# A graph network's two aggregation stages: double-buffered single blocks, with row vectors spread over the partitions by TensorE

## The edit

Both aggregation stages go one block a turn, two buffers for each tile, with TensorE, VectorE and ScalarE handling block t in turn t and finishing block t−1, and SyncE storing block t−2. The marks `keep` come as one 2 KB row on one partition, and in the second layer so do the weights; TensorE multiplies a column of ones (`ones`, 1 x 128) by the row into the PSUM tile `pB`, from where VectorE reads it in the product and the scan. In the first layer the weights still come as a 256 KB broadcast.

```diff
--- before.py
+++ after.py
@@ -1533,115 +1533,135 @@
 def aggregate(nc, g, layer):
 
 
-    by = Cut(4)
-    H = by.H
+    line = Line(2, 4, 2)
     ctx = ExitStack()
     pre = f"g{layer}_"
-    ev = events(g, pre, "wt sc hT tr ro pq pe".split())
+    ev = events(g, pre, "bc wt sc hT tr ro pq pe".split())
     s_0 = g.sem(pre + "zero")
-    l_a, l_k, l_x, w_r, w_q = ([g.sem(f"{pre}{n}{h}") for h in range(H)] for n in ("la", "lk", "lx", "wr", "wq"))
+    l_a, l_k, l_x, w_r, w_q = ([g.sem(f"{pre}{n}{k}") for k in range(2)] for n in ("la", "lk", "lx", "wr", "wq"))
     with ctx:
-        sb, each_part, bank = by.allocators(nc, ctx, pre)
-        al, keep, wt, agg, hT = (each_part(n, [P, HW]) for n in ("al", "keep", "wt", "agg", "hT"))
-        rows = each_part("rows", [P, J, P])
+        sb = lambda n, s: ctx.enter_context(nc.sbuf_tensor(pre + n, s, F32))
+        two = lambda n, s: [sb(f"{n}{k}", s) for k in range(2)]
+        bank = lambda n, s: [ctx.enter_context(nc.psum_tensor(f"{pre}{n}{k}", s, F32)) for k in range(2)]
+        keep, wt, agg, hT = two("keep", [1, HW]), sb("wt", [P, HW]), two("agg", [P, HW]), two("hT", [P, HW])
+        al = two("al", [1 if layer else P, HW])
+        ones = sb("ones", [1, P])
+        rows = two("rows", [P, J, P])
         if layer:
-            x1 = each_part("x1", [P, J, P])
+            x1 = two("x1", [P, J, P])
         else:
-            pq = each_part("pq", [R_, HW])
-        pT, pQ = bank("pT"), bank("pQ")
+            pq = two("pq", [R_, HW])
+        pB, pT, pQ = bank("pB", [P, 2, HW]), bank("pT", [P, HW]), bank("pQ", [P, HW])
         table, first = (g.h_tab, 0) if layer == 0 else (g.tab, N)
         block = ctx.enter_context(nc.Block())
 
         @block.sync
         def _(sp):
-            def load(i, part):
-                for h in part:
-                    wait_alone(g, sp, ev.sc, by.before(i, h))
-                    sp.dma_start(al[h][:, :], by.row_part(g.alpha_s, i, h)).then_inc(l_a[h], 16)
-                    sp.dma_start(keep[h][:, :], by.row_part(g.keep_s, i, h)).then_inc(l_k[h], 16)
+            def turn(at):
+                b = at(0)
+                if b:
+                    s = b.slot(2)
+                    wait_alone(g, sp, ev.sc, b.back(2))
+                    alpha = g.alpha_s[b.span()].unsqueeze(0) if layer else b.row_part(g.alpha_s)
+                    sp.dma_start(al[s][:, :], alpha).then_inc(l_a[s], 16)
+                    sp.dma_start(keep[s][:, :], g.keep_s[b.span()].unsqueeze(0)).then_inc(l_k[s], 16)
                     if layer:
-                        wait_alone(g, sp, ev.ro, by.before(i, h))
-                        sp.dma_start(x1[h][:, :, :], by.edge_rows(g.tab, N, i, h)).then_inc(l_x[h], 16)
-
-            def store(i, part):
-                for h in part:
-                    wait_alone(g, sp, ev.ro, by.now(i, h))
-                    sp.dma_start(by.edge_rows(table, first, i, h), rows[h][:, :, :]).then_inc(w_r[h], 16)
+                        wait_alone(g, sp, ev.ro, b.back(2))
+                        sp.dma_start(x1[s][:, :, :], b.edge_rows(g.tab, N)).then_inc(l_x[s], 16)
+                d = at(2)
+                if d:
+                    s = d.slot(2)
+                    wait_alone(g, sp, ev.ro, d.now())
+                    sp.dma_start(d.edge_rows(table, first), rows[s][:, :, :]).then_inc(w_r[s], 16)
                     if not layer:
-                        wait_alone(g, sp, ev.pe, by.now(i, h))
-                        sp.dma_start(g.pq_s[:, by.span(i, h)], pq[h][:, :]).then_inc(w_q[h], 16)
-
-            by.sweep_ahead(sp, load, store)
-            for h in range(H):
-                sp.wait_ge(w_r[h], 16 * by.turns(h))
+                        wait_alone(g, sp, ev.pe, d.now())
+                        sp.dma_start(g.pq_s[:, d.span()], pq[s][:, :]).then_inc(w_q[s], 16)
+            line.sweep(sp, turn)
+            for k in range(2):
+                sp.wait_ge(w_r[k], 16 * len(range(k, line.COUNT, 2)))
                 if not layer:
-                    sp.wait_ge(w_q[h], 16 * by.turns(h))
+                    sp.wait_ge(w_q[k], 16 * len(range(k, line.COUNT, 2)))
 
         @block.vector
         def _(v):
-            by.credit(v, ev.wt, ev.sc)
-            v.memset(agg[H - 1][:, HW - 1:HW], 0.0).then_inc(s_0, 1)
-            v.wait_ge(s_0, 1)
+            line.credit(v, ev.wt, ev.sc)
             if layer:
-                by.credit(v, ev.ro)
-
-            def body(i, part):
-                for h in part:
-                    v.wait_ge(l_a[h], 16 * i + 16)
-                    v.tensor_tensor(wt[h][:, :], g.state.msg[:, by.span(i, h)], al[h][:, :], ALU.mult).then_inc(ev.wt, 1)
-                for h in part:
-                    v.wait_ge(ev.wt, by.now(i, h))
-                    v.wait_ge(l_k[h], 16 * i + 16)
-                    v.wait_ge(ev.hT, by.before(i, h))
-                    v.wait_ge(ev.sc, by.now(i, h) - 1)
-                    v.tensor_tensor_scan(agg[h][:, :], keep[h][:, :], wt[h][:, :], agg[h - 1][:, HW - 1:HW], ALU.mult, ALU.add).then_inc(ev.sc, 1)
-                if layer:
-                    for h in part:
-                        v.wait_ge(ev.tr, by.now(i, h))
-                        v.wait_ge(l_x[h], 16 * i + 16)
-                        v.wait_ge(w_r[h], 16 * i)
-                        v.tensor_tensor(rows[h][:, :, :], four(pT[h][:, :]), x1[h][:, :, :], ALU.add).then_inc(ev.ro, 1)
-
-            by.sweep(v, body)
+                line.credit(v, ev.ro)
+            v.memset(ones[:, :], 1.0).then_inc(s_0, 1)
+            v.memset(agg[1][:, HW - 1:HW], 0.0).then_inc(s_0, 1)
+            v.wait_ge(s_0, 2)
+
+            def turn(at):
+                b, d = at(0), at(1)
+                if b:
+                    s = b.slot(2)
+                    v.wait_ge(ev.bc, b.now())
+                    if not layer:
+                        v.wait_ge(l_a[s], 16 * b.uses(2) + 16)
+                    v.wait_ge(ev.sc, b.back(1))
+                    v.tensor_tensor(wt[:, :], g.state.msg[:, b.span()], pB[s][:, 0, :] if layer else al[s][:, :], ALU.mult).then_inc(ev.wt, 1)
+                    v.wait_ge(ev.wt, b.now())
+                    v.wait_ge(ev.hT, b.back(2))
+                    v.tensor_tensor_scan(agg[s][:, :], pB[s][:, 1, :], wt[:, :], agg[1 - s][:, HW - 1:HW], ALU.mult, ALU.add).then_inc(ev.sc, 1)
+                if d and layer:
+                    s = d.slot(2)
+                    v.wait_ge(ev.tr, d.now())
+                    v.wait_ge(l_x[s], 16 * d.uses(2) + 16)
+                    if d.k >= 2:
+                        v.wait_ge(w_r[s], 16 * d.uses(2))
+                    v.tensor_tensor(rows[s][:, :, :], four(pT[s][:, :]), x1[s][:, :, :], ALU.add).then_inc(ev.ro, 1)
+            line.sweep(v, turn)
 
         @block.scalar
         def _(a):
-            by.credit(a, ev.hT, ev.pe)
+            line.credit(a, ev.hT, ev.pe)
             if not layer:
-                by.credit(a, ev.ro)
-
-            def body(i, part):
-                for h in part:
-                    a.wait_ge(ev.sc, by.now(i, h))
-                    a.wait_ge(ev.tr, by.before(i, h))
+                line.credit(a, ev.ro)
+
+            def turn(at):
+                b, d = at(0), at(1)
+                if b:
+                    s = b.slot(2)
+                    a.wait_ge(ev.sc, b.now())
+                    a.wait_ge(ev.tr, b.back(2))
                     if not layer:
-                        a.wait_ge(ev.pq, by.before(i, h))
-                    a.activation(hT[h][:, :], agg[h][:, :], ACT.Relu, bias=g.b1_col[:, layer:layer + 1]).then_inc(ev.hT, 1)
-                if not layer:
-                    for h in part:
-                        a.wait_ge(ev.tr, by.now(i, h))
-                        a.wait_ge(w_r[h], 16 * i)
-                        a.activation(rows[h][:, :, :], four(pT[h][:, :]), ACT.Copy).then_inc(ev.ro, 1)
-                        a.wait_ge(ev.pq, by.now(i, h))
-                        a.wait_ge(w_q[h], 16 * i)
-                        a.activation(pq[h][:, :], pQ[h][0:R_, :], ACT.Copy).then_inc(ev.pe, 1)
-
-            by.sweep(a, body)
+                        a.wait_ge(ev.pq, b.back(2))
+                    a.activation(hT[s][:, :], agg[s][:, :], ACT.Relu, bias=g.b1_col[:, layer:layer + 1]).then_inc(ev.hT, 1)
+                if d and not layer:
+                    s = d.slot(2)
+                    a.wait_ge(ev.tr, d.now())
+                    if d.k >= 2:
+                        a.wait_ge(w_r[s], 16 * d.uses(2))
+                        a.wait_ge(w_q[s], 16 * d.uses(2))
+                    a.activation(rows[s][:, :, :], four(pT[s][:, :]), ACT.Copy).then_inc(ev.ro, 1)
+                    a.wait_ge(ev.pq, d.now())
+                    a.activation(pq[s][:, :], pQ[s][0:R_, :], ACT.Copy).then_inc(ev.pe, 1)
+            line.sweep(a, turn)
 
         @block.tensor
         def _(pe):
-            by.credit(pe, ev.tr, ev.pq)
-
-            def body(i, part):
-                for h in part:
```

(30 more changed lines are left out.)

## The program it belongs to

```python
def _rgat_layer(h, src, dst, edge_type, W, q, k, b):
    ...
    xw = jnp.einsum('nf,rfg->rng', h, W)
    out_j = xw[edge_type, src]
    ...
    alpha = _segment_softmax(logits, dst, n)
    agg = jax.ops.segment_sum(alpha[:, None] * out_j, dst, num_segments=n)
    return agg + b
for l in range(W.shape[0]):
    h = _rgat_layer(h, src, dst, edge_type, W[l], att_q[l], att_k[l], bias[l])
    h = jax.nn.relu(h)
```

## Baseline

| | before |
|---|---|
| time, median of three runs | 5611.0 us |
| lowest, highest | 5608.93, 5620.62 us |
| profiled execution | 5610.36 us |
| its span on the core | 5608.6 us |
| VectorE busy | 3840.0 us (68%) |
| TensorE matmul busy | 3354.9 us (60%) |
| ScalarE busy | 2225.3 us (40%) |
| memory traffic, mean | 94 GB/s |

### One profiled run, no edit

How to read it: one execution, slowest core, us unless ns; L and a number is a source line. 1 busy time by engine, 2 the same in 40 slices (tenths; PEclk the granted TensorE clock), 3 DMA queues, 4 the chain that set the end, 5 groups by cost and what they waited for, 6 DMA issues and landing times. The chain is left out here.

```text
span 5608.6 us, 73105 instructions
## 1 busy us (share of the span) xinstructions
PE 3354.9 (60%) x12438; PEld 1879.4 (34%) x12438; DVE 3840.0 (68%) x11605; ACT 2225.3 (40%) x5717; POOL 2472.6 (44%) x2819
## 2 busy tenths in 40 slices
PE   6766666666444436997579952466674333305776
PEld 1244444444233222443124421244443111102333
DVE  7787777777433335887656655577776888786776
ACT  0166666666434442221431111233333666503443
POOL 0166666666566664652046610232322555403444
PEclk9877777777766668998789975577676666657887
DMA  2133333333244341221743227532331333303332
GB/s 42 36 110 113 107 109 111 113 114 112 83 106 111 105 98 51 58 53 38 212 120 63 64 50 230 151 89 70 84 83 49 95 94 96 103 15 99 110 111 86
DMA packets 605453, 524.85 MB, mean 94 GB/s; under 512 B 168724, under 2 KB 465134, under 8 KB 605236
## 3 DMA queue, kind: packets, MB, share of 16 engines
q1 hardware_dynamic: 557396, 421.53, 25.6%
q0 software_dynamic: 48000, 102.76, 7.7%
HBM read 319.70 MB, written 208.92 MB: 94 GB/s over the span
## 5 line engine op out<-in xcount | busy, mean ns | idle before, releaser
L1349 DVE SCALAR_TENSOR_TENSOR r_masked<-r_typ,r_hT 128x512 f32<-128x512 f32 x800 | 548.7, 698 | 233.6 <-ACT r_hT L1369 111.8
L1398 PE MATMUL r_pM<-r_masked,wr 128*128 128x512 f32 x1600 | 700.9, 599 | 5.3 <-DVE r_masked L1349 5.3
L1398 PEld LDWEIGHTS r_pM<-r_masked,wr 128*128 128x128 f32 x1600 | 306.9, 193 | 383.8 <-issue 354.5
L935 PE MATMUL nd_pO<-nd_nT,w 128*128 128x512 f32 x400 | 303.6, 928 | 171.4 <-ACT nd_nT L885 171.4
L2154 POOL DMA_INDIRECT out<-o_base,o_at_o x200 | 225.8, 1129 | 279.7 <-DVE o_base L2195 230.0
L1372 ACT ACTIVATE msg<-r_pM 128x512 f32 (+1 forms) x100 | 59.7, 597 | 644.1 <-PE r_pM L1398 637.8
L1705 POOL COPY i_at_s<-row_x 128x4 int32 (+1 forms) x50 | 9.8, 197 | 668.0 <-DVE i_x L1724 343.8
L1099 POOL DMA_INDIRECT r_xs<-tab,r_at_s x200 | 252.9, 1264 | 88.2 <-issue 47.9
L1099 POOL DMA_INDIRECT r_xs<-h_tab,r_at_s x200 | 240.4, 1202 | 87.6 <-issue 54.0
L943 PE MATMUL nd_pO<-wu,nd_u 128*128 128x128 f32 x800 | 205.6, 349 | 99.3 <-DVE nd_u L826 99.3
L587 PE MATMUL q_pS<-ident,q_y 128*128 128x128 f32 x200 | 53.1, 433 | 350.2 <-DVE q_y L581 330.6
(11 more groups left out here) (406 smaller groups left out, 10170.5 us busy)
## 6 DMA issues: line engine op xcount, KB each, us to landing
xz<-nd_xz SPq DMA_DIRECT2D x100, 520.0 KB
nd_xz<-in_x SPq DMA_DIRECT2D x100, 256.0 KB
tab<-nd_x SPq DMA_DIRECT2D x100, 256.0 KB
out<-nd_ot SPq DMA_DIRECT2D x100, 256.0 KB
r_typ<-vec_s SPq DMA_DIRECT2D x100, 256.0 KB
g_al<-alpha_s SPq DMA_DIRECT2D x100, 256.0 KB, 4.8
g_keep<-keep_s SPq DMA_DIRECT2D x100, 256.0 KB
e_keep<-keep_s SPq DMA_DIRECT2D x50, 256.0 KB
```

The source lines that it names most:

```text
L935: last = pe.matmul(pO[h % 2][:, k, :], g.w12[:, k * P:(k + 1) * P], nT[h][:, :], start=True, stop=True)
L1349: v.scalar_tensor_tensor(masked[:, n % NM, :], typ[h][:, :], float(r), hT[h][:, :], ALU.is_equal, ALU.mult).then_inc(ev.mk, 1)
L1398: pe.matmul(pM[h][:, :], g.wr[:, layer * R_ + r, :], masked[:, n % NM, :], start=(r == 0), stop=(r == R_ - 1)).then_inc(ev.mm, 1)
```

## Measured

Run time went up by 2.1%.

| | before | after |
|---|---|---|
| time, median of 8 runs | 5615.38 us | 5733.3 us |
| lowest, highest | 5608.47, 5623.46 us | 5726.57, 5740.42 us |
| ratio after / before | | 1.021 (95% interval 1.0199 to 1.0222) |
| profiled execution, its span | 5610.36, 5608.6 us | 5752.08, 5750.3 us |
| first layer's stage | 157.5 us | 255.2 us |

The change made the kernel 118 us slower. A stage's time is taken from VectorE's clearing of `g_agg` at its head to ScalarE's table load that opens the next stage. The two stages grew by 97.7 and 32.9 us, 130.6 together, in one profiled execution each. That execution's span grew by 141.7 us, so some 11 us of it lie elsewhere, nearly all behind the second layer's stage, where nothing was changed. The profiled execution after stands 19 us above the median, so the 130.6 us and the 118 us of the medians agree only to some 10 or 20 us.

What follows compares the result with a forecast made beforehand. The prediction took the round through two buffers, shared by two blocks, as the bound, not bandwidth. First layer +97 us and second layer +10 us over 5615.38 us led to a forecast of 5715 us, range 5650 to 5770.

Steps and rivals of the forecast that it cites:

- a load waits for a round of two blocks: Both layers: block t+1's load waits for the scan of t−1 and SyncE's store of t−2; two blocks cost at least one round.
- First layer, forecast +97 us: First layer's 50 blocks: 4.8 us a block against 2.86 before, so +97 us.
- The sum for two blocks: First layer: ScalarE operations, issues, landing, matmul passes, product, scan and waits sum to about 9.8 to 10.7 us.
- The landing of the weights: First layer's round: the weights' transfer lands in about 4.0 us, some of it due to a second load beside it.
- ScalarE to SyncE: First layer's round, after ScalarE's operations: issue of the queued store and loads on SyncE, 0.7 us.
- The two spreading passes: First layer's round: two TensorE matmul passes that spread the marks, 1.0 to 1.9 us by the clock.
- Second layer, forecast +10 us: Second layer: 9.3 to 11.1 us for two blocks, about 4.7 to 5.0 a block against 4.6, so +10 us.
- Four spreading passes: Second layer's round: four TensorE passes that spread the rows, 2.0 to 3.8 us.
- the landing of two short rows: Second layer's round: two short rows land behind two 256 KB transfers in about 2.4 us.
- The round and not bandwidth bounds it: Both layers: the round through two buffers, not transfer bandwidth, was claimed to set the time.
- The traffic saved gave nothing back: Both layers: one 256 KB broadcast fewer per first-layer block, two per second-layer block, claimed to save no time.
- The way to the other side: Transfers within 1.5 us, high clock, rounds 6 to 7 us, kernel near 5580 us; chance of faster 0.13.

## Review

### Why the prediction was right, and where its terms were off

The forecast was 5715 us in a range of 5650 to 5770; 5733.3 was measured, 118 us over the 5615.38 of before. The direction and the main cause hold; the second layer was undersized, terms of the first layer's sum were wrong in opposite ways, and in both layers TensorE at its low clock, a second bound close beneath the first, was overlooked.

- **The main cause: a load waits for a round of two blocks.** The change halved the buffers and put each load of weights and marks behind the scan two blocks back and, in SyncE's order, behind the store of an older block that ScalarE feeds after that scan. The round is the way from that scan through the store, the load and TensorE's spreading of the row to the next scan on the same buffer; two blocks share one. With four buffers and loads a block ahead, and all else of the change kept, the two stages fell from 522.8 to 416.9 us, the kernel from 2.1% above the one before to 0.39%. With SyncE's order altered alone it stood at 0.78% above. With the rows broadcast by transfers as before, so that TensorE spread nothing, but single blocks and two buffers kept, it was still 1.87% above, and its stages stood 82 and 28 us above those of before; the change as it is made that 98 and 33.
- **First layer, forecast +97 us: measured +97.7.** The sum for two blocks was 9.8 to 10.7 us, of which 9.6 was taken (4.8 a block); the trace had 10.25 from product to product. Its terms fared worse. The landing of the weights was put at 4.0 us, read from the stage's start where a second load ran beside it. In the trace the wait was for the marks and for TensorE: it began to spread the marks at 2808.13, 2.8 us after their load was issued at 2805.36, and had been busy with other matmuls until then. In the block before, where it did wait, the marks had landed 2.1 us after their issue (2801.20 to 2803.28). ScalarE to SyncE was put at 0.7 us for all issues; from the end of ScalarE's last copy (2803.25 + 0.57 = 2803.82) to the issue of the marks at 2805.36 it was 1.5 us. The two spreading passes took 2.07 us, above the 1.0 to 1.9 allowed for them. The errors cancelled, so that the exact hit is partly luck. TensorE, which the sum has only as one term of the round, owed 4.85 us a block at 0.50 of full clock. With that clock raised to 0.84 and the round kept, the stage stood at 250.9 us, so the round alone is enough; with the round eased, the clock rose in part of the stage or most of it, and the falls of 56 us (SyncE's order alone) and 84 us (four buffers) hold both effects.
- **Second layer, forecast +10 us: measured +32.9.** This is the step that was mis-sized. The round was put at 9.3 to 11.1 us for two blocks, 4.65 to 5.55 a block, and its lower part was taken; one block measured in the trace took 5.18. Four spreading passes were given 2.0 to 3.8 us, and at 0.50 of full clock they took 2.04 + 1.91 = 3.95 us. The 2.4 us for the landing of two short rows had no row behind it then; after the change the weights' row landed within 2.4 and 1.8 us of its issue (3561.33 to 3563.70, 3567.06 to 3568.88). A second bound was overlooked: with four transposes TensorE owed 4.75 us a block, as it did back to back once loads came ahead, against 4.6 that the whole block took before. "The round and not bandwidth bounds it" was true, but TensorE stood close behind. With its clock raised to 0.85 by matmuls over 128 partitions the stage fell by only 17 us, to 250.3, because the round was there; with the round eased it fell by 22, to 245.7, because TensorE was there. With both removed it fell by 113, to 154.6. So each bound hides the other: undoing the spreading gained 5 us while the round stood, and 68 us (245.7 against 178.1) once loads came ahead.
- **The traffic saved gave nothing back: right.** In the second layer's stage the transfer engines went from 79% busy to 34%, and the stage grew. The saving became time only where neither the round nor the low clock bound: with loads ahead the stage took 178.1 us with the rows broadcast by transfers, and 154.6 with TensorE spreading them at 0.98 of full clock (159 with the clearing of the padded tiles ahead of it).
- **The way to the other side**, short transfers and a high clock with rounds of 6 to 7 us and the kernel near 5580 us, did not come: two blocks took 10.25 us in the first layer and 10.36 (2 x 5.18) in the second. Its clock half was tried, and 0.85 changed nothing for the kernel (ratio 1.0215) while the round stayed.

### What to carry to other kernels

When buffers go from four to two, write down the round of one buffer from its last reader to its next, and include every wait that stands ahead of the load in the issuing engine's own order: moving an older block's store behind the load gave back 56 of the 98 us here (part of it through TensorE's clock, which rose with it), and needed no further buffer. A stage can have two bounds of nearly the same size; each experiment on one alone then shows 17 or 22 us where removing both shows 113. Work given to TensorE must be priced at the clock that it will run at, which a trace of the same kind of matmul shows, and the relief to the transfers counts only if a transfer's bandwidth, not its place in the order, was what the stage waited for.

### What the runs showed of the hardware

TensorE's clock did not follow from its being busy. In the second layer it was 91% busy and stayed at 0.50 (1.2 GHz) to the end; with loads ahead it was busy 40.00 of 40 us, still at 0.50. The same matmuls with the same 512 columns, contracted over 128 partitions of which 127 held zeros, were granted 0.85 at 64% busy (154.4 of 243 us), and 0.98 with loads ahead. What differed is the number of partitions of the spreading matmuls' weights and of their moving operand; the values spread were the same. Transposes over 128 partitions, a fifth of TensorE's time in that stage (4 x 0.28 of 5.18 us), did not raise it. In the first layer, where a block had two one-partition passes beside transposes and two passes over 128 partitions, the clock came up to 1.00 once loads came ahead, and was 0.59 on the mean without.

The Trainium skill, "TensorE: Matmul & The Clock Gate", under "What's actually happening", has the low clock as the default of an idle array and says that activity releases it. The stretches at 91% to 100% busy and 0.50 don't agree; the measurements decide here, and why the one-partition matmuls left the clock low stays open.

The same page, under "Why this matters for your kernels", says that a matmul contracted over 32 partitions takes as long as one over 128. For one partition against 128 the traces agree at a given clock: at 0.50 the pair of passes for the marks took 1.91 us with one partition and with 128, and at full clock 1.09 to 1.12 us with one (SyncE's order altered alone, first layer) and 1.10 to 1.12 with 128 (loads ahead). It was the clock that made the one-partition form slower.

Transfers alone reached a share of 1.00 and 301 GB/s over a stage of 172 us with single blocks and loads ahead, where the order of four blocks had left them at 0.79 and 226.
